# q and k turned by VectorE in 32x32 blocks instead of by TensorE, with the low half ahead of the weight split, and V's first store ahead of the stack transfers

**Profiler page.** One profiled execution on the slowest core, in us unless ns is written; L12 is line 12 of the kernel. 1 busy time (PEld: TensorE's weight loads), 2 busy tenths in 40 slices (PEclk: granted clock), 3 DMA queues, 4 the chain that ended last, 5 costly groups with the idle time before them and its releaser, 6 DMA issues.

```text
span 1372.3 us, 36304 instructions
## 1 busy us (share of the span) xinstructions
PE 1330.4 (97%) x15012; PEld 687.2 (50%) x15012; DVE 772.8 (56%) x1779; ACT 503.8 (37%) x1019; POOL 481.3 (35%) x328
## 2 busy tenths in 40 slices
PE   5999999999999999699999999999999999999998
PEld 3455444444444444244345566566556565444443
DVE  4664366665666661112678888888888888111111
ACT  6453011111111110000027777777777777700000
POOL 5652000000000000000004556655555566687665
PEclk9999999999999999899999999999999999999999
DMA  6545122222222226722221333333333331334543
GB/s 244 177 170 182 54 67 71 69 69 69 69 69 69 69 69 144 195 70 69 70 63 43 88 95 91 92 89 86 93 89 85 91 96 39 100 134 157 165 138 123
DMA packets 143800, 138.00 MB, mean 101 GB/s; under 512 B 81969, under 2 KB 110769, under 8 KB 143474
## 3 DMA queue, kind: packets, MB, share of 16 engines
q1 hardware_dynamic: 79199, 99.55, 23.8%
q10 hardware_dynamic: 64467, 36.50, 10.3%
HBM read 93.42 MB, written 42.21 MB: 99 GB/s over the span
## 4 chain that ended last, share of the span: by engine, by line
PE 94%; DMA 2%; DVE 2%; SPq 1%; ACT 1%; issue 1%; POOL 0%; DVEq 0%; ACTq 0%; POOLq 0%
PE ps L1038 55%; PE ps L1108 9%; PE ps L1169 9%; PE ps L1192 9%; PE ps L1197 5%; PE ps L1172 2%; PE ps L1085 2%; SPq L357 1%; PE ps L1027 1%; PE ps L1202 1%; DMA v_scr<-arena 1%; DMA arena<-in_k_fill 1%; DMA arena<-in_x 0%; DVE arena L899 0%; DVE small L830 0%
## 5 line engine op out<-in xcount | busy, mean ns | idle before, releaser
L1038 PE MATMUL ps<-arena 128*128 128x512 f16 x3584 | 791.3, 381 | 16.4 <-DVE arena L899 11.2
L1038 PEld LDWEIGHTS ps<-arena 128*128 128x128 f16 (+1 forms) x3584 | 348.5, 98 | 434.3 <-issue 14.5
L760 ACT ACTIVATE arena<-ps 128x512 f32<-128x512 f32 (+3 forms) x768 | 330.7, 498 | 132.4 <-PE ps L1172 81.4
L619 POOL TENSOR_TENSOR arena<-arena 128x2048 f32<-128x2048 f32 (+1 forms) x48 | 201.8, 4204 | 345.6 <-ACT arena L760 343.3
L940 DVE CUSTOM_DVE_ANT_0 ps<-ps,arena 128x128 f32<-128x128 f32 (+3 forms) x512 | 240.3, 518 | 66.0 <-PE ps L1108 63.6
L1169 PE MATMUL ps<-arena 128*32 128x512 f16 (+3 forms) x3072 | 258.9, 326 | 3.0 <-DVE arena L899 1.4
L1108 PE MATMUL ps<-arena 127*32 127x512 f16 (+3 forms) x3072 | 239.7, 327 | 0.2
L668 ACT ACTIVATE arena<-arena 128x512 f32 (+1 forms) x64 | 40.0, 627 | 472.6 <-DMA arena<-in_wqkv_t 313.4
L899 DVE TENSOR_SCALAR arena<-ps 128x1024 f32<-128x1024 f32 x48 | 58.8, 1224 | 216.4 <-PE ps L1038 187.7
L944 DVE TENSOR_REDUCE arena<-ps 128x1 f16<-128x512 f32 x256 | 163.0, 683 | 16.7 <-PE ps L1108 16.7
L1192 PE MATMUL ps<-arena 128*32 128x512 f32 (+3 forms) x1536 | 162.1, 486 | 0.5 <-issue 0.3
(11 more groups left out here) (53 smaller groups left out, 801.4 us busy)
## 6 DMA issues: line engine op xcount, KB each, us to landing
arena<-in_x SPq DMA_DIRECT2D x32, 512.0 KB, 5.2
arena<-in_wqkv_t SPq DMA_DIRECT2D x48, 256.0 KB, 3.0
arena<-k_scr ACTq DMA_DIRECT2D x39, 256.0 KB
base_scr<-arena SPq DMA_DIRECT2D x16, 512.0 KB, 3.0
v_scr<-arena SPq DMA_DIRECT2D x16, 512.0 KB, 2.9
arena<-r_scr SPq DMA_DIRECT2D x32, 256.0 KB
arena<-base_scr SPq DMA_DIRECT2D x16, 512.0 KB, 4.1
out_dram<-arena SPq DMA_DIRECT2D x16, 512.0 KB, 6.1
```

The costliest lines, as they stand in the source:

```text
L619: nc.gpsimd.tensor_tensor(acc[:, :, at:HALF], former, p32[k % PSLOTS][:, :, 0:w], ALU.add)\
L760: nc.scalar.activation(p32[k % PSLOTS][:, j, 0:w], ps[:, TRB[x % RB], 0:w], ACT.Exp, scale=SCALE).then_inc(exp_done, 1)
L1038: ins = nc.tensor.matmul(dst[c], lhs(k, a), wparts[:, k, b, c * HALF:(c + 1) * HALF], start=(k == 0 and (a, b) == order[0]), stop=(k == KT ...
```

**Starting point.**

| | before |
|---|---|
| time, median of 3 runs | 1375.58 us (1372.02 to 1378.19) |
| profiled execution, its own time | 1374.1 us |
| its span in the trace | 1372.3 us |
| busy share: TensorE (PE), weight load (PEld), VectorE (DVE), ScalarE (ACT), GpSimd (POOL) | 97%, 50%, 56%, 37%, 35% |
| share of PE in the chain that ended last | 94% |
| score products with strided operands after the change, L1108 and L1169, busy | 239.7 and 258.9 us |

**Reference program.**

```python
xn = _layernorm(x, axis=-1)
# attention, ALiBi and causal
qkv = jnp.clip(jnp.einsum('bsd,ed->bse', xn, Wqkv), -8.0, 8.0)
q, k, v = jnp.split(qkv, [D_MODEL, 2 * D_MODEL], axis=-1)
q = _layer_norm(q, q_ln_w, q_ln_b)
k = _layer_norm(k, k_ln_w, k_ln_b)
...
scores = jnp.einsum('bqhd,bkhd->bhqk', q, k) * scale
scores = scores + slopes[None, :, None, None] * rel[None, None]
scores = jnp.where(causal[None, None], scores, jnp.float32(-1e+30))
probs = jax.nn.softmax(scores, axis=-1)
out = jnp.einsum('bhqk,bkhd->bqhd', probs, v).reshape(B, S, D_MODEL)
attn = jnp.einsum('bsd,ed->bse', out, Wout)
# binarized product
W = alpha * jnp.sign(weight_real)
ffn = jnp.einsum('bsi,oi->bso', xn, W) + bias
x = x + attn + ffn
```

**Patch.** VectorE turns the normalized tile in 32x32 blocks (`nc.vector.transpose(ut[p], u[p])`), from SBUF to SBUF: partition 32a+x, column 32h+d becomes partition 32a+d, column 32h+x. Nothing is turned by TensorE in the stages Q and K. ScalarE and VectorE take the halves from `ut` in SBUF; the low half of a tile now comes in VectorE's next step, after the statistics and ahead of that step's `split_lo`, and the high half ahead of `split_hi`. The tiles of the two sequences alternate in the stages Q and K. The scratch and the stacks get a layout by blocks of 32 tokens, so the stores write runs of 2 KB where they wrote 256 bytes, the stack loads read runs of 256 bytes where they read 1 or 2 KB (5 transfers a group where there were 8), and the products that read a stack take their moving operand in runs of 32 columns. The rows of maxima enter a stack in 4 transfers instead of 1. In V's stage the first store of v stands ahead of the stack transfers, and these follow three to a tile.

```diff
         xl = [f16(split_at + s * DM + DM // 2, DM) for s in range(2)]
+        ut = [f32(split_at + s * DM, DM) for s in range(2)]
...
-        LOADS = 8
+        LOADS = 5
+        ROW_PARTS = 16 * (P // DH)
...
-            b, h0, s = n // NG, n % NG * GH, n % STACKS
-            toks = slice(b * SEQ, (b + 1) * SEQ)
-            hq = q_scr[h0:h0 + GH, :, toks].rearrange("j r t -> r j t")
-            hk = k_scr[h0:h0 + GH, :, toks].rearrange("j r t -> r j t")
-            if part < 2:
-                dst, src = ks[s][part:2 * DH:2], hk[0:2 * DH:2]
+            b, g, s = n // NG, n % NG, n % STACKS
+            cols = slice(g * GH * DH, (g + 1) * GH * DH)
+            both = [scr[b, :, :, :, :, cols].rearrange("a t s d x -> (s d) (a t) x") for scr in (q_scr, k_scr)]
+            q, k = [stack[s].rearrange("p a t j x -> p (a t) (j x)") for stack in (qs, ks)]
+            if part == 0:
+                dst, src = k[0:DH], both[1][0:DH]
+            elif part == 1:
+                dst, src = k[DH:3 * DH], both[1]
             elif part == 2:
-                dst, src = ks[s][2 * DH:3 * DH], hk[1:2 * DH:2]
+                dst, src = ks[s][3 * DH:3 * DH + 3].rearrange("p a t j x -> p (a t j x)"), k_extra[g]
             elif part == 3:
-                dst, src = ks[s][3 * DH:3 * DH + 3], k_extra[h0:h0 + GH].rearrange("j r t -> r j t")
+                dst, src = q[0:2 * DH], both[0]
             else:
...
+                dst, src = q[2 * DH:3 * DH], both[0][0:DH]
...
+        def half_of(blk, b, i, part):
+
+            scr = {Q: q_scr, K: k_scr}[blk]
+            return scr[b, :, bass.ds(i, 1), part].rearrange("a o d x -> a (o d) x")
...
-            def store_low(blk, t, p):
+            def store_low(blk, t, p, j):
                 sp.wait_ge(lo_done, ready(t + NT * (blk - 1)))
-                sp.dma_start(rows_of({Q: q_scr, K: k_scr}[blk], 1, t),
-                             tl[p].rearrange("p (m t) -> p m t", t=P)).then_inc(tl_st[p], 16)
+                sp.dma_start(half_of(blk, p, j, 1), tl[p]).then_inc(tl_st[p], 16)
...
             def row_a_in(n):
                 sp.wait_ge(nat_out, use(n, ROWA) + 1 + RB)
-                sp.dma_start(qs[n % STACKS][P - 1:P, 0], row_a[n % 2][0:16, :]).then_inc(rowa_ld, 16)
+                for a in range(P // DH):
+                    sp.dma_start(qs[n % STACKS][P - 1:P, a, 0:QT // 2].rearrange("p t j x -> p (t j) x"),
+                                 row_a[n % 2][0:16, a * DH:(a + 1) * DH]).then_inc(rowa_ld, 16)
...
             sp.wait_ge(fill_ld, 16 * 2 * STACKS)
-            for n in range(STACKS):
-                for part in range(LOADS):
-                    load_part(sp, n, part)
             store_v(0, 0)
             for t in range(2, NT):
                 load_w(WO, t, t % 2, t // 2)
+                for m in range(3 * (t - 2), min(3 * (t - 1), STACKS * LOADS)):
+                    load_part(sp, m // LOADS, m % LOADS)
                 store_v(t - 1, 1 - t % 2)
...
-                nc.scalar.activation(th[p], banks(4 + 2 * p, 2), ACT.Copy).then_inc(hi_done, 1)
+                nc.scalar.activation(th[p], ut[p], ACT.Copy).then_inc(hi_done, 1)
...
+                    if not first:
+                        turn_out(blk, q - 1, 1 - p, j if p else j - 1)
+                    elif blk == K:
+                        turn_out(Q, NT - 1, 1, NT // 2 - 1)
                     split_hi(blk + 1, t, p, j)
...
-                nc.vector.tensor_tensor(tl[p], banks(4 + 2 * p, 2), th[p], ALU.subtract).then_inc(lo_done, 1)
+                nc.vector.tensor_tensor(tl[p], ut[p], th[p], ALU.subtract).then_inc(lo_done, 1)
...
-                    statistics(g, p, lambda: split_lo(blk + 1, t, p, j))
+
+                    def between():
+                        if not first:
+                            turned_low(q - 1, 1 - p, (j if p else j - 1) + NT // 2 * (blk - 1))
+                        elif blk == K:
+                            turned_low(q - 1, 1, NT // 2 - 1)
+                        split_lo(blk + 1, t, p, j)
+
+                    statistics(g, p, between)
...
-                    if not first:
-                        turned_low(q - 1, 1 - p, (j if p else j - 1) + NT // 2 * (blk - 1))
-                    elif blk == K:
-                        turned_low(q - 1, 1, NT // 2 - 1)
+                    dve.wait_ge(u_done, ready(q))
+                    dve.wait_ge(lo_done, slot_free(q))
+                    nc.vector.transpose(ut[p], u[p]).then_inc(qt_done, 1)
...
+            def by_tile(dst):
+
+                return dst.rearrange("p (t a x) -> p t a x", a=P // DH, x=DH)
+
+            def tiles_of(stack, j, at, width):
+
+                return stack[:, :, at // P:(at + width) // P, j].rearrange("p a t x -> p t a x")
...
-            def turn_qk(q, p):
-
-                pe.wait_ge(u_done, ready(q))
-                pe.wait_ge(lo_done, slot_free(q))
-                for m in range(KT):
-                    ins = nc.tensor.transpose(ps[:, 4 + 2 * p + m // 4, (m % 4) * P:(m % 4 + 1) * P],
-                                              u[p][:, m * P:(m + 1) * P], idf)
-                ins.then_inc(qt_done, 1)
...
-                    block_product(blk, t, p)
-                    if blk == K or not first:
-                        turn_qk(t + (NT * (blk - 1) - 1), 1 - p)
+                    block_product(blk, t, p, tile=p * QT + j)
...
-                        at = i % 4 * P + r
-                        ins = nc.tensor.matmul(ps[r:r + DH, NATB[use(s, pos) % RB], col:col + width],
-                                               q[0:P - 1, i // 4, j, at:at + DH], k[0:P - 1, j, key:key + width],
-                                               start=True, stop=True)
+                        dst = ps[r:r + DH, NATB[use(s, pos) % RB], col:col + width]
+                        ins = nc.tensor.matmul(by_tile(dst), q[0:P - 1, r // DH, i, j],
+                                               tiles_of(k[0:P - 1], j, key, width), start=True, stop=True)
...
-                    ins = nc.tensor.matmul(dst, k[:, j, t * P + r:t * P + r + DH], q[:, qb, j, at:at + w],
+                    ins = nc.tensor.matmul(by_tile(dst), k[:, r // DH, t, j], tiles_of(q, j, q0, w),
                                            start=True, stop=not diagonal)
```

More of the change, by code:

```diff
@@ L68, in build_program @@
                   ident_h, ident_b, mask_nat, mask_tr, q_fill, k_fill, k_extra, out):
-    q_scr = nc.dram_tensor("q_scr", [HEADS, 2 * DH, TOK], F16, kind="Internal").ap()
-    k_scr = nc.dram_tensor("k_scr", [HEADS, 2 * DH, TOK], F16, kind="Internal").ap()
+    q_scr = nc.dram_tensor("q_scr", [BATCH, P // DH, QT, 2, DH, HEADS * DH], F16, kind="Internal").ap()
+    k_scr = nc.dram_tensor("k_scr", [BATCH, P // DH, QT, 2, DH, HEADS * DH], F16, kind="Internal").ap()
     v_scr = nc.dram_tensor("v_scr", [NT, P, HEADS * DH], F32, kind="Internal").ap()
@@ L131, in build_program @@
         stack_at = [turn_at - 4 * DM, turn_at, ln_at]
-        qs = [f16(a, GH * SEQ).rearrange("p (a j t) -> p a j t", a=2, j=GH) for a in stack_at]
-        ks = [f16(a + GH * SEQ // 2, GH * SEQ).rearrange("p (j t) -> p j t", j=GH) for a in stack_at]
+        qs = [f16(a, GH * SEQ).rearrange("p (a t j x) -> p a t j x", a=P // DH, j=GH, x=DH) for a in stack_at]
+        ks = [f16(a + GH * SEQ // 2, GH * SEQ).rearrange("p (a t j x) -> p a t j x", a=P // DH, j=GH, x=DH)
+              for a in stack_at]
         PSLOTS = 4
@@ L157, in build_program @@
         ones_w = f32(at, DH); at += DH
-        idf = f32(at, P); at += P
         assert at <= WORDS, at
@@ L200, in build_program @@
         tl_st = [sem(f"tl_st{s}") for s in range(2)]
-        idf_set = sem("idf_set")
         v_st = [sem(f"v_st{s}") for s in range(2)]
@@ L414, in _ @@
             sp.dma_start(alpha_scr.rearrange("(o n) -> o n", o=1), alpha[0:1, :]).then_inc(alpha_st, 16)
-            def rows_of(scr, part, t):
-                return scr.rearrange("(m h) (d s) t -> s (h d) m t", h=GH, s=2)[part][:, :, bass.ds(t * P, P)]
-            def store_low(blk, t, p):
+            def store_low(blk, t, p, j):
                 sp.wait_ge(lo_done, ready(t + NT * (blk - 1)))
-                sp.dma_start(rows_of({Q: q_scr, K: k_scr}[blk], 1, t),
-                             tl[p].rearrange("p (m t) -> p m t", t=P)).then_inc(tl_st[p], 16)
+                sp.dma_start(half_of(blk, p, j, 1), tl[p]).then_inc(tl_st[p], 16)
             for s in range(2):
@@ L427, in _ @@
                 if blk == V:
-                    store_low(Q, NT - 1, 1)
+                    store_low(Q, NT - 1, 1, NT // 2 - 1)
                 with sp.Fori(0, NT // 2 - 1) as j:
                     load_w(blk, j * 2 + 1, 1, j)
-                    store_low(blk - 1, j * 2, 0)
+                    store_low(blk - 1, j * 2, 0, j)
                     load_w(blk, j * 2 + 2, 0, j + 1)
-                    store_low(blk - 1, j * 2 + 1, 1)
+                    store_low(blk - 1, j * 2 + 1, 1, j)
```

(69 more changed lines are left out.)

**Estimate beforehand.** TensorE was taken to bound the kernel where the change acts: 1375.6 - 28 (turns) + 2.4 (split waits) - 11 (V's first store) = 1339 us, 8 times in 10 between 1331 and 1362, chance of faster 0.88.

**Effect.** New time over old: 0.9747, so faster.

The changed kernel takes 1341.47 us, the median of 4 runs (1339.47 to 1342.34), against 1376.88 us for the kernel before, measured beside it. The ratio is 0.9747, 95% interval 0.9719 to 0.9775: 35 us faster. The profiled execution has a span of 1340.5 us against 1372.3.

What follows compares the result with a forecast made beforehand.

Steps and rivals of the forecast that it cites:

- TensorE's time for the turns: Stages q and k: 32 turns of 0.87 us leave TensorE, all on the path that sets the end, minus 28 us.
- VectorE's 32x32 block transpose: On VectorE: reads and writes 128x1024 f32 in SBUF, where passes of that size take 1.2 to 1.3 us.
- VectorE's step for a tile: Stages q and k: grows from 8.5 us to about 9.9 us, still under TensorE's product of 10.36 us.
- The strongest way to the other side: A block transpose of 3.5 us makes VectorE's step 12 us; about 1392 us in all. Chance of slower 0.09.
- The waits for the last weight split: TensorE's two waits, 5.0 us in all, each grow by 1.2 us for the low half ahead: plus 2.4 us.
- the wait that was predicted: V's stage: TensorE's 11.2 us wait behind V's first store goes once that store is ahead: minus 11 us.
- the stores of q and k in long runs: Stores of q and k become long runs; no wait expected from them.
- the stack transfers with runs of 256 bytes: The stack reads 256-byte runs, which the stores had already; no wait expected.
- the attention products: They read moving data in runs of 32 columns and were expected to keep their time.

**Why the prediction was right, and which of its steps were off.**

**TensorE's time for the turns was the cost.** In the kernel before, TensorE turned each tile of q and k behind its product of the next tile; the prediction took 32 of these turns, 0.87 us each, off the path that sets the end: 28 us. The mechanism held: products that came every 11.23 us (the prediction read 11.24) come every 10.36 us. With the turns put back on TensorE and VectorE's block transposes kept, the kernel took 1363.3 us, 23 us more than the changed kernel by the ratios, and its products came every 11.24 us again. So most of the 35 us gained is TensorE's time for the turns; this is the main cause of the measured outcome, and V's first store is the second. The number of turns was 2 too high: the turn behind the last product of a stage ran in TensorE's wait for the last weight split and cost nothing, so 30 turns came off the path, 26 us.

**VectorE had the room, and little more.** The prediction costed VectorE's 32x32 block transpose by passes of the same size, 1.2 to 1.3 us; it takes 1.25 us. It put VectorE's step for a tile at 9.9 us, where its own 8.5 us and such a pass make 9.7 to 9.8; measured are 9.72 us from the clip to the end of the transpose, under the 10.36 us of TensorE's product. The Trainium skill, "Vector Engine (DVE) Microarchitecture Reference", section 3.8, says that the transpose is pipelined to sustain one element per cycle per lane; this trace agrees, since a pass that only clips the same 128x1024 elements takes 1.22 us. The strongest way to the other side, a transpose of 3.5 us, did not come. With every block transpose made twice, the kernel took 1349.3 us: VectorE's step came to 0.2 us over TensorE's product, so what was left free is under one more pass a tile. TensorE did not pay this tile by tile; its two waits at the ends of the stages grew from 9.0 to 15.1 us.

**The waits for the last weight split were mis-sized.** At the end of the stages Q and K, TensorE waits until VectorE has split the next stage's last piece of weight. The change puts VectorE's pass for the low f16 half of the tile before ahead of that split, and the prediction added one such pass of 1.2 us to each wait, 2.4 us in all. The waits grew from 5.0 to 9.0 us. A low half each is 2.4; the rest is the turn that had stood just ahead of each wait and is gone (that part is the 2 turns above, told from the other side, and lengthens nothing). What does cost is the clock. Behind the wait at the end of stage Q, TensorE's granted clock is 0.50, its level of 1.2 GHz, for 3.2 us and 0.60 on the mean of the next 3 us, and the 16 products of stage K take 168.68 us instead of 165.8 (16 times 10.36). In the kernel before the first product of K lost 0.17 us. The windows of the kernel after, ahead of the wait, in it, and behind it (columns: stretch, length, busy time and count of PE, PEld, DVE, ACT, POOL, granted clock, DMA share, GB/s):

```profile
304.00:314.00 10.00, 10.00 (x48) 4.49 (x46) 8.27 (x9) 1.60 (x3) 0.74 (x2) 1.00 0.28 78
314.00:318.80 4.80, 0.32 (x2) 0.00 (x0) 4.38 (x6) 1.15 (x2) 0.00 (x0) 0.87 0.18 43
318.80:322.00 3.20, 3.18 (x8) 1.20 (x9) 2.23 (x3) 0.00 (x0) 0.74 (x2) 0.50 0.49 121
322.00:325.00 3.00, 3.00 (x9) 1.08 (x8) 1.66 (x2) 1.06 (x1) 0.00 (x0) 0.60 0.21 79
325.00:330.00 5.00, 5.00 (x25) 2.27 (x24) 0.00 (x0) 0.63 (x1) 0.00 (x0) 1.00 0.20 50
```

The prediction had no term for this, some 2.7 us in stage K. With the split put ahead of the low half in the last step of each stage alone, the waits came to 6.7 us. The two low halves are so shown. That the length of the wait alone sets what the clock costs is not: the kernel before and the one with only V's first store moved are alike up to the second of these waits and wait 2.5 us at both, but the tile's product behind took 10.53 us at the first and 12.23 us at the second in the one, and 12.22 and 10.53 us in the other, in one execution each. The Trainium skill, "TensorE: Matmul & The Clock Gate", Part 1, says that the same kernel shows a different number of products at the low clock from run to run; these numbers agree with it.

**V's first store was worth the wait that was predicted, a low clock behind it, and in the new layout more.** In V's stage TensorE waited 11.2 us for V's first store, which stood behind the stack transfers in SyncE's queue; the prediction took this wait away. The store moved ahead of them alone, on the kernel before, gained 13.7 us: the wait, and 1.8 us of low clock behind it for which the prediction had no term. With everything else changed but this store left behind the stack transfers, the kernel took 1359.5 us, because the wait was then 17.9 us. The two parts measured alone, 13.7 and 15 us, add to less than the 35 of both: the new layout alone lengthens this wait by 6.7 us, and the moved store hides that.

**The layout's side costs.** The prediction expected no wait from the stores of q and k in long runs, nor from the stack transfers with runs of 256 bytes. That held only because V's first store was moved. With it left behind the stack transfers, the last low half of k landed in 5.82 us instead of 2.61, 3.2 us more, and from the first stack transfer to the landing of V's first store it was 28.7 us instead of 26.3. The prediction expected the attention products to keep their time with a moving operand in runs of 32 columns; they did (the transposed score products of 512 columns take 380 ns after, 379 ns before; the whole stretch from V's last clip to the last output tile +0.5 us).

**The sum, step by step.** By the stretches between the last clips: stage Q -12.2 us (14 turns); stage K -9.2 (15 turns are -13.1, the low half +1.2, the clock +2.7); V -12.9 (one turn -0.9, the wait -11.2, the clock behind it -1.8, the low half +1.2, the first product of V 0.3 less slow). That is -34.3 us in the profiled executions, against -37 predicted; the medians of the runs differ by 35. The two turns counted too many (1.8 us) and the clock left out (2.7 us) are what the prediction missed; the clock gained behind V's removed wait, left out too, gave 1.8 us back. That 1339 us came within 3 us of the measured 1341.5 is in part luck: errors of both signs partly cancelled.

**What to carry to other kernels.**

A turn of 32-wide head blocks can leave TensorE for VectorE at the price of one plain pass, if the layouts behind it can take blocks and VectorE's wait in each step covers the pass and the time by which TensorE's step gets shorter (here 2.85 us of wait for 1.25 and 0.87): go by the wait that the rows show, not by the busy share. An engine that is a little too slow for its step need not show inside the stage; here it showed in the wait at the stage's end. Work that TensorE does between a stage's last product and a wait that is longer than it was free here, so count only what stands between two products, and look for the low clock behind every wait that grows. Where one queue carries loads and stores, an order on another engine that looks free can close a loop through the next load; try the new order in the step where it matters alone.

**What the runs showed of the hardware.**

The stores of q and k became longer runs and yet slower (2 KB where they were 256 bytes). The same last low half of k, 256 KB, landed in 2.61 us before and 5.82 us in the new layout (chains of waits; the first line is of the kernel before, the second of the changed kernel with the stack transfers put ahead of V's first store):

```profile
525.64 2.61 DMA k_scr<-arena
```

```profile
504.95 5.82 DMA k_scr<-arena
```

While this store flies alone, the 16 DMA engines are busy to 0.20 in the kernel after (windows, the last three columns are clock, DMA share and GB/s):

```profile
508.00:513.00 5.00, 5.00 (x25) 2.29 (x24) 0.00 (x0) 0.00 (x0) 0.00 (x0) 1.00 0.20 52
```

A mean of 0.20 is what 3.2 fully busy engines would give. In this window of the kernel after lie 132 packets, 4 of them under 512 bytes, for a store of 128 runs of 2 KB; the same store before left 1040 packets for its 1024 runs, 16 more than runs. The Trainium skill, "DMA: Bandwidth & Descriptors", section "Why a DMA increments its semaphore by 16 and not by 1", says that a DMA runs on the largest number of engines, up to 16, that divides the slowest dimension of both its access patterns; the slowest dimension of the new destination is 4, and a share of 0.20 agrees with 4 engines of 16, as do the 4 and the 16 packets beyond the runs. The engines were not told apart in a run. The weight pieces share the queue with these stores and land in 6.1 us where they landed in 3.0 (median of 48). The slowing stands only where these stores do: pieces issued in the stages Q and K land in 6.2 and 6.4 us (medians) where they landed in 2.9 and 3.0, pieces issued in stage F in 4.1 us in both kernels and in stage V, beside V's stores, in 3.3 us in both. No wait of TensorE came from it in the changed kernel; with the split ahead of the low half in every step, VectorE waited for the weight in each step, and TensorE's waits at the ends of the stages came to 12.6 us.
